# Masking the expert inputs instead of the hidden values, and thinner head-spreading matmuls, in a two-layer decoder kernel

## The chip, the cores and the metric

The kernel runs on one core of one Trainium2 chip. The metric is device time in microseconds (us) of one execution, lower is better. A core has these engines, each with a queue of its own: TensorE (PE in the profile, with its weight loads shown apart as PEld), VectorE (DVE), ScalarE (ACT), GpSimd (POOL) and SyncE (SP), which only issues DMAs here. Engines wait for each other through semaphores.

## The reference

A decoder with two layers works on 4 x 256 = 1024 tokens of width 256, in f32. Each of its six parts adds to the residual `x`. The change touches the first two parts.

```python
def _phi(z):
    return jax.nn.elu(z) + 1.0
...
# layer 0, attention: linear attention with decay, 16 heads of 16
q = _phi(to_bhtd(q)); k = _phi(to_bhtd(k)); v = to_bhtd(v)
running_kv = _decay_scan(k * v, decay, init)
running_ksum = _decay_scan(k, decay, init)
den = jnp.clip(jnp.sum(q * running_ksum, axis=-1, keepdims=True), EPS_DEN, None)
out = q * running_kv / den
out = out.transpose(0, 2, 1, 3).reshape(B, T, Hid) @ w_out
...
# the six parts in turn
x = x + _L0_attn_ref(_layernorm(x), w_qkv, w_out, decay_param)
x = x + _L0_xattn_ref(_layernorm(x), token_ids, ctx, ctx, ctx)
x = x + _L0_ffn_ref(_layernorm(x), ...)
x = x + _L1_attn_ref(_layernorm(x), ...)
x = x + _L1_xattn_ref(_layernorm(x), ctx, ...)
x = x + _L1_ffn_ref(_layernorm(x), ...)
```

The second part (`_L0_xattn_ref`) is a layer of four experts whose weights are the four slices of the context tensor. The token id picks the expert: expert e takes the ids from e*3125 up to (e+1)*3125 (the first also all below, the last also all above). With h the up-projection of a token by its expert, the part computes silu(h)*h and projects that down with the same slice.

## The kernel before

Tokens lie on partitions in 8 tiles of 128 (`NT`), or, turned, on the free axis with the width in 2 chunks of 128 (`DC`) and the tokens in 2 halves of 512 (`NH`, `HALF`). Each part of the decoder is a `Block`: every engine has its own program in it, and the next block starts when all engines have ended theirs. So the parts run one after the other, and only the loads of weights reach across.

Linear attention, `linear_attention`, prefix `a_`. After the norm, TensorE projects q, k and v, VectorE and ScalarE apply phi, VectorE runs the two scans. The product q*run_k is summed over each head by a matmul with the 0/1 matrix `head_of` (L289, output `sums`, 8 columns each, 16 of them for each chunk). VectorE clips the sums and takes the reciprocal (L400, L401, `inverse`). TensorE turns `inverse` (L299), ScalarE copies the 16 rows into `inverseT` (L351), TensorE spreads each head's value over its 16 rows of width with the 0/1 matrix `spread` (L306, 4 matmuls of 512 columns), VectorE multiplies (L408), and TensorE makes the output projection (L313), whose 8 tiles VectorE adds to `x` while it takes the statistics of the next norm (L411, L94, L96). In `spread` and `inverseT` 16 of 128 rows hold data. The others are zero, for which L236 and L241 clear the tiles on GpSimd, and L306 contracts over all 128 rows.

Into this block the keys and values of a later cross attention are slipped: 12 items (`CONTEXT_ITEMS`), each a pair of matmuls by `context(n)` (L271 or L275) and a copy out of PSUM by ScalarE (`take_context`, L339 or L342). Nine of them (`CONTEXT_FIRST`) run before the last head sums. Item 9 and one more matmul with the identity, whose result nobody reads (L293), run between the head sums and L299. Items 10 and 11 run behind the output projection.

Token experts, `token_experts`, prefix `m_`. After the norm (L111 on VectorE, turned by L135, copied by L143 into `xT`), VectorE makes four masks of 1024 tokens from the ids (L498 to L506). TensorE computes for each of the 16 groups (expert e, chunk f, half h) the up-projection of all tokens (L470), ScalarE takes the silu into `hid` (L490), VectorE multiplies by h (L511), and GpSimd multiplies by the expert's mask (L457). The down-projection (L479) sums over the four experts in PSUM, tile by tile, and starts when GpSimd has masked the last but one group.

`keep_busy(nc, bank, ident, count)` (L121) issues `count` matmuls of 512 columns with the identity whose results nobody reads (L124).

An f32 matmul shows as two MATMUL records, a turn (L135, L299) as one.

Of the kernel before, what the change touches and what calls it, by code (L numbers as in the profile page):

```python
# [11 lines left out]
ALU = mybir.AluOpType  # L12
# [3 lines left out]
P = 128  # L16
B, T, D = 4, 256, 256
N = B * T
NT = N // P
DC = D // P  # L20
# [107 lines left out]
def norm_tensor(nc, pe, ln, ident):  # L128

    for t in range(NT):  # L130
        pe.wait_ge(ln.normed, ln.tiles + t + 1)
        if t >= 2:
            pe.wait_ge(ln.copied, ln.tiles + t - 1)
        for c in range(DC):
            last = nc.tensor.transpose(ln.turned[:, t % 2, c * P:(c + 1) * P], ln.xn[:, t, c * P:(c + 1) * P], ident[:, :])  # L135
        last.then_inc(ln.turned_ready, 1)
# [41 lines left out]
def linear_attention(nc, sh, i):  # L178
    x, xT, ident, cw = sh.x, sh.xT, sh.ident, sh.cw
    with ExitStack() as ctx:  # L180
# [4 lines left out]
        decay = sb("decay", [P, DC])  # L185
        gain = sb("gain", [P, DC, N])
        head_of = sb("head_of", [P, P // HD0])
        spread = sb("spread", [P, D])
        inverse, inverseT = sb("inverse", [P, NT, DC, P // HD0]), sb("inverseT", [P, N])
        exps, relus = sb("exps", [P, 4, HALF]), sb("relus", [P, 4, HALF])  # L190
        q, k, kv = sb("q", [P, DC, N]), sb("k", [P, DC, N]), sb("kv", [P, DC, N])
        run_k, run_kv = sb("run_k", [P, DC, N]), sb("run_kv", [P, DC, N])
# [27 lines left out]
        @block.gpsimd  # L220
        def _(pool):
            nc.gpsimd.memset(sh.kv.parts[:, :, :, PARTS - 1, :], 0.0).then_inc(sh.kv.zeroed, 1)
            norm_pool(nc, pool, ln, 0)
            nc.gpsimd.memset(head_of[:, :], 1.0).then_inc(consts, 1)
            pool.wait_ge(consts, 1)
            nc.gpsimd.affine_select(out=head_of[:, :], in_=head_of[:, :], compare_op=ALU.is_ge, fill=0.0, base=0,
                                    pattern=[[-HD0, P // HD0]], channel_multiplier=1).then_inc(consts, 1)
            pool.wait_ge(consts, 2)
            nc.gpsimd.affine_select(out=head_of[:, :], in_=head_of[:, :], compare_op=ALU.is_ge, fill=0.0, base=HD0 - 1,
                                    pattern=[[HD0, P // HD0]], channel_multiplier=-1).then_inc(consts, 1)  # L230

            nc.gpsimd.memset(gain[:, :, :], 1.0).then_inc(consts, 1)
            pool.wait_ge(consts, 4)
            nc.gpsimd.memset(gain[:, :, :].rearrange("p c (b t) -> p (c b) t", t=T)[:, :, 0:1], 0.0).then_inc(consts, 1)
            pool.wait_ge(consts, 5)
            nc.gpsimd.memset(spread[:, :], 0.0).then_inc(consts, 1)  # L236
            pool.wait_ge(consts, 6)
            heads = spread[:, :].rearrange("p (h d) -> p h d", d=HD0)
            nc.gpsimd.affine_select(out=heads, in_=heads, compare_op=ALU.not_equal, fill=1.0, base=0,
                                    pattern=[[-1, HEADS0], [0, HD0]], channel_multiplier=1).then_inc(consts, 1)  # L240
            nc.gpsimd.memset(inverseT[:, :], 0.0).then_inc(consts, 1)  # L241
            for c in range(DC):
                pool.wait_ge(scanned, c + 1)
                nc.gpsimd.tensor_tensor(kv[:, c, :], q[:, c, :], run_kv[:, c, :], ALU.mult).then_inc(qkv_ready, 1)
            norm_pool(nc, pool, ln, ln.norms + 1)

        @block.tensor
        def _(pe):
# [31 lines left out]
            for c in range(DC):  # L280
# [6 lines left out]
                for t in range(NT):  # L287
# [1 line left out]
                    last = nc.tensor.matmul(sums[:, 0, at:at + P // HD0], k[:, c, t * P:(t + 1) * P], head_of[:, :],  # L289
                                            start=True, stop=True)  # L290
            last.then_inc(sums_ready, 1)
            context(CONTEXT_FIRST)
            nc.tensor.matmul(proj[:, 0, 0:D], ident[:, :], ident[:, :].rearrange("p (o n) -> p o n", o=1).broadcast_to([P, D // P, P]),  # L293
                             start=True, stop=True)
            pe.wait_ge(inverse_ready, 1)
            pe.wait_ge(cw.taken, CONTEXT_FIRST + 1)
            for t in range(NT):
                h, n = divmod(t, HALF // P)
                last = nc.tensor.transpose(ln.turned[0:HEADS0, h, n * P:(n + 1) * P],  # L299
# [8 lines left out]
            for t in range(NT):  # L308
# [4 lines left out]
                    last = nc.tensor.matmul(out[:, t % 2, 0:D], q[:, c, t * P:(t + 1) * P], w_out[:, c, :],  # L313
                                            start=(c == 0), stop=(c == DC - 1))
                last.then_inc(out_ready, 1)
            for n in range(CONTEXT_FIRST + 1, CONTEXT_ITEMS):
                context(n)

        @block.scalar
        def _(act):  # L320
# [22 lines left out]
                                         bias=cw.b_v[:, c:c + 1]).then_inc(cw.taken, 1)  # L343

            act.wait_ge(cw.loaded, CONTEXT_LOADS)
            for n in range(CONTEXT_FIRST + 1):
                take_context(n)
            act.wait_ge(consts, 8)
            for h in range(NH):
                act.wait_ge(inverse_turned, h + 1)  # L350
                nc.scalar.copy(inverseT[0:HEADS0, h * HALF:(h + 1) * HALF], ln.turned[0:HEADS0, h, :]).then_inc(inverse_copied, 1)  # L351
            for n in range(CONTEXT_FIRST + 1, CONTEXT_ITEMS):
                take_context(n)

        @block.vector
# [72 lines left out]
def token_experts(nc, sh, i):  # L428
# [3 lines left out]
    with ExitStack() as ctx:  # L432
        sb, ps, sem = scope(nc, ctx, "m0_")
        ln = norm_buffers(sb, ps, sh)
        ids, idf = sh.ids, sb("idf", [P, N])
        mask = sb("mask", [P, EXPERTS_T, N])
        hid = sb("hid", [P, EXPERTS_T, DC, N])
        up = ps("up", [P, 4, HALF])
        out = ps("out", [P, 2, HALF])
        loaded = sh.tokens_loaded  # L440
        masks_ready, hid_masked = sem("masks_ready"), sem("hid_masked")
        up_ready, silu_ready, hid_ready, out_ready, out_added = (
            sem("up_ready"), sem("silu_ready"), sem("hid_ready"), sem("out_ready"), sem("out_added"))
        groups = [(e, f, h) for e in range(EXPERTS_T) for f in range(DC) for h in range(NH)]
# [5 lines left out]

        @block.gpsimd
        def _(pool):
            for i, (e, f, h) in enumerate(groups):
                at = slice(h * HALF, (h + 1) * HALF)
                pool.wait_ge(masks_ready, e + 1)
                pool.wait_ge(hid_ready, i + 1)
                nc.gpsimd.tensor_tensor(hid[:, e, f, at], hid[:, e, f, at], mask[:, e, at], ALU.mult).then_inc(hid_masked, 1)  # L457
            norm_pool(nc, pool, ln, ln.norms + 1)

        @block.tensor  # L460
        def _(pe):
            norm_tensor(nc, pe, ln, ident)
            pe.wait_ge(loaded, 32)
            for i, (e, f, h) in enumerate(groups):
                if i < NH:
                    pe.wait_ge(ln.copied, ln.tiles + (h + 1) * NT // NH)
                if i >= 4:
                    pe.wait_ge(hid_ready, i - 3)
                for d in range(DC):
                    last = nc.tensor.matmul(up[:, i % 4, :], ctxT[:, d, e * D + f * P:e * D + (f + 1) * P],  # L470
                                            xT[:, d, h * HALF:(h + 1) * HALF], start=(d == 0), stop=(d == DC - 1))
                last.then_inc(up_ready, 1)
            for t in range(NT):
                pe.wait_ge(hid_masked, len(groups) - NH + t * P // HALF + 1)
                if t >= 2:
                    pe.wait_ge(out_added, t - 1)
                for e in range(EXPERTS_T):
                    for f in range(DC):
                        last = nc.tensor.matmul(out[:, t % 2, 0:D], hid[:, e, f, t * P:(t + 1) * P],  # L479
                                                ctxT[:, f, e * D:(e + 1) * D], start=(e == f == 0),  # L480
                                                stop=(e == EXPERTS_T - 1 and f == DC - 1))
                last.then_inc(out_ready, 1)
            keep_busy(nc, up[:, 0, :], ident, 4)
# [1729 lines left out]
```

## Time and profile before

| | |
|---|---|
| time, median of 3 runs | 1032.24 us (1029.61 to 1035.98) |
| the profiled execution | 1035.98 us, its span 1034.2 us |
| linear attention | from 6 to 72.8 us of the span |
| token experts | from 72.8 to about 137 us |
| TensorE busy over the span | 789.0 us (76%) |
| VectorE busy over the span | 737.9 us (71%) |
| ScalarE busy over the span | 502.8 us (49%) |
| GpSimd busy over the span | 547.3 us (53%) |
| mean granted clock of TensorE | 0.877 of full speed |

Shares over the whole span say little on the change, which sits in the first 137 us. There the timeline has to be read block by block. The granted clock has two levels, 1.00 (2.4 GHz) and 0.50 (1.2 GHz); values between are means over a stretch with both.

### The profile page before, as it was taken

Reading aid. Unit: us, or ns where it says so; the run is one execution under the profiler, and the core shown is the slowest. Engines: PE = TensorE matmul, PEld = TensorE weight load, DVE = VectorE, ACT = ScalarE, POOL = GpSimd, SP = SyncE. Lnnn points to the kernel's source line nnn. Section 1 sums busy time; section 2 is a strip of 40 time slices with the busy share of each in tenths; the row PEclk is TensorE's granted clock in tenths of the full one; section 3 lists DMA queues with packets and bytes.
Section 4 is the critical chain, followed back from the end, with each engine's and each line's share of the span. In section 5 each row is a group of like instructions: output and inputs, shape, how many; then the busy total and the mean of one; then the engine's idle time right before and its main releaser. Section 6 shows DMA issues by size and latency. Waiting matters only on the chain. (4 is left out here: it accounts for less than half of the span.)

```text
span 1034.2 us, 13496 instructions
## 1 busy us (share of the span) xinstructions
PE 789.0 (76%) x4641; PEld 501.4 (48%) x4641; DVE 737.9 (71%) x1285; ACT 502.8 (49%) x771; POOL 547.3 (53%) x412
## 2 busy tenths in 40 slices
PE   4989999766777777777789797677777777839980
PEld 2554844345566566655652375523333333526540
DVE  4865275499999999999824364799999994414552
ACT  2323022464664565655510463698888883115520
POOL 3206100599999989999510133187777763050005
PEclk9999999978989988989999899978766776779995
DMA  4010030000000000000043002799999995032114
GB/s 167 1 50 32 1 130 0 0 1 1 1 1 1 1 0 1 1 1 1 1 164 123 1 1 105 213 163 181 187 170 166 170 181 90 2 127 77 62 63 122
DMA packets 152547, 71.34 MB, mean 69 GB/s; under 512 B 138780, under 2 KB 148446, under 8 KB 151327
## 3 DMA queue, kind: packets, MB, share of 16 engines
q1 hardware_dynamic: 150942, 66.27, 28.6%
q0 software_dynamic: 1536, 4.20, 1.3%
q8 instruction: 38, 0.62, 0.3%
q14 instruction: 31, 0.25, 0.1%
HBM read 27.46 MB, written 9.44 MB: 36 GB/s over the span
## 5 line engine op out<-in xcount | busy, mean ns | idle before, releaser
L747 POOL TENSOR_TENSOR r_pairs<-r_side_exp 128x1035 f32<-128x1035 f32 x128 | 244.8, 1949 | 0.0
L830 ACT ACTIVATE r_w<-r_w,r_scale 128x1001 f32<-128x1001 f32 (+1 forms) x128 | 142.0, 1138 | 127.6 <-DVE r_w L910 119.8
L1628 ACT ACTIVATE c_probs<-c_scores,c_bias,c_q_scale 128x1024 int16<-128x1024 f32 x128 | 154.2, 1204 | 30.3 <-DVE c_bias L1641 21.5
L1565 POOL CAST kv_parts<-c_probs 128x1024 bf16<-128x1024 int16 x128 | 132.4, 1041 | 54.6 <-ACT c_probs L1628 54.0
L1639 DVE TENSOR_REDUCE c_neg_max<-c_scores 128x1 f32<-128x1024 f32 x128 | 155.5, 1215 | 6.3 <-PE c_scores L1578 6.1
L802 PE MATMUL r_head_sum<-ident,r_w 128*128 128x128 f32 (+1 forms) x1024 | 130.3, 287 | 33.6 <-ACT ctxT L841 14.0
L802 PEld LDWEIGHTS r_head_sum<-ident,r_w 128*128 128x128 f32 (+1 forms) x1024 | 122.6, 151 | 51.5 <-ACT r_w L830 27.5
L1578 PE MATMUL c_scores<-c_kT,c_placed 128*128 128x512 bf16 x256 | 105.1, 505 | 52.0 <-ACT c_probs L1628 48.3
L902 DVE SCALAR_TENSOR_TENSOR r_chosen<-r_pairs,r_kept,r_z 128x1024 f32<-128x1024 f32 (+1 forms) x112 | 137.4, 1272 | 2.3 <-ACT r_sims L815 2.0
L910 DVE TENSOR_TENSOR r_w<-r_pairs,r_chosen 128x1024 f32<-128x1024 f32 (+1 forms) x112 | 130.2, 1205 | 0.0
L778 PE MATMUL r_head_sum<-r_up,ctxT 128*128 128x256 f32 (+1 forms) x256 | 70.3, 442 | 23.4 <-ACT ctxT L841 23.4
L778 PEld LDWEIGHTS r_head_sum<-r_up,ctxT 128*128 128x128 f32 (+1 forms) x256 | 57.1, 226 | 35.2 <-ACT ctxT L841 25.2
L1588 PEld LDWEIGHTS c_mixed<-c_v,c_pT 128*128 128x128 bf16 x1024 | 45.4, 103 | 45.7 <-issue 24.7
L768 PE MATMUL r_z<-r_down,r_hT 128*128 128x512 f32 (+1 forms) x64 | 39.1, 744 | 32.6 <-DVE r_chosen L902 32.6
L1921 POOL DMA_INDIRECT e_row<-expert_rows,e_place x16 | 15.4, 964 | 87.8 <-DMA expert_rows<-e_made 83.2
L1578 PEld LDWEIGHTS c_scores<-c_kT,c_placed 128*128 128x128 bf16 x256 | 16.9, 105 | 81.9 <-ACT c_probs L1628 75.6
L118 POOL TENSOR_TENSOR ln_rstd<-ln_rstd,ln_minus_half 128x8 f32<-128x8 f32 x6 | 9.9, 1652 | 87.3 <-DVE ln_rstd L104 85.4
L1588 PE MATMUL c_mixed<-c_v,c_pT 128*128 128x32 bf16 x1024 | 45.6, 184 | 4.4 <-DMA c_pT<-kv_parts 4.1
L731 POOL TENSOR_TENSOR r_w<-r_pairs,r_w 128x1001 f32<-128x1001 f32 x16 | 34.3, 2142 | 14.7 <-DVE r_w L902 14.7
L768 PEld LDWEIGHTS r_z<-r_down,r_hT 128*128 128x128 f32 x64 | 13.4, 231 | 46.7 <-DVE r_chosen L902 36.0
L1108 POOL TENSOR_TENSOR b_p<-b_p,b_row_sum 128x1024 f32<-128x1024 f32 x8 | 15.2, 1897 | 32.4 <-DVE b_row_sum L1215 32.3
L715 POOL TENSOR_TENSOR r_below_max<-r_best 128x128 f32<-128x128 f32 x8 | 3.2, 405 | 53.9 <-DVE r_best L870 53.9
(301 smaller groups left out, 1456.6 us busy)
## 6 DMA issues: line engine op xcount, KB each, us to landing
sorted_rows<-b_zeros SPq DMA_DIRECT2D x1, 3072.0 KB, 19.8
e_row<-sorted_rows SPq DMA_DIRECT2D x6, 512.0 KB, 6.4
expert_rows<-e_made SPq DMA_DIRECT2D x6, 512.0 KB, 2.9
en_w<-in_w SPq DMA_DIRECT2D x1, 2992.0 KB, 11.4
ew_w<-in_w SPq DMA_DIRECT2D x1, 2992.0 KB, 12.1
ew_w_near<-in_w_near SPq DMA_DIRECT2D x1, 2176.0 KB, 20.5
r_up<-in_up SPq DMA_DIRECT2D x1, 2048.0 KB, 10.3
c_pT<-kv_parts SPq DMA_TRANSPOSE x128, 3.3
```

Of the source, the lines that this page charges most:

```text
L747: nc.gpsimd.tensor_tensor(pairs[:, v % MADE, :].rearrange("p (a b) -> p a b", b=KEYS), a.broadcast_to([P, ROWS, KEYS]), b.broadcast_to([P, ...
L768: last = nc.tensor.matmul(z[:, j, 0:hi - lo], r.hT[:, t * P:(t + 1) * P], r.down[:, lo:hi], start=True, stop=True)
L778: last = nc.tensor.matmul(head_sum[:, 0, 0:D], wT[0:n, b, :], r.up[0:n, b, :], start=(b == 0), stop=(b == PB - 1))
L802: last = nc.tensor.matmul(head_sum[0:m, b // 4, (b % 4) * P:(b % 4 + 1) * P], w[:, v % RING, b * P:b * P + m], ident[:, :], start=(h == 0 ...
L830: nc.scalar.activation(w[:, v % RING, 0:COLS[f]], w[:, v % RING, 0:COLS[f]], ACT.Silu, scale=scale[:, t % 2, h:h + 1]).then_inc(silu_done, 1)
L902: nc.vector.scalar_tensor_tensor(to, products(v), kept[:, t % 2, h, TOP - 1:TOP], flat(z[:, :, :], f), ALU.is_ge, ALU.mult).then_inc(picke ...
L910: nc.vector.tensor_tensor(w[:, v % RING, 0:COLS[f]], products(v), flat(chosen[:, (v - pool_count(v)) % 2, :, :], f), ALU.mult).then_inc(we ...
L1565: nc.gpsimd.tensor_copy(rounded[:, u % ROUNDED, :], probs[:, u % RING, :]).then_inc(rounded_ready, 1)
L1578: last = nc.tensor.matmul(scores[:, u % SCORED, n, :], placed[:, t % 2, h // 2, h % 2, :], s.kT[:, h // 2, n * HALF:(n + 1) * HALF], start ...
L1588: last = nc.tensor.matmul(mixed[:, 0, h * PAIR_C:(h + 1) * PAIR_C], pT[:, u % TURNED, n, :], s.v[:, n, h // 2 * PAIR_C:(h // 2 + 1) * PAIR ...
L1628: nc.scalar.activation(probs[:, u % RING, :], scores[:, u % SCORED, :, :].rearrange("p a b -> p (a b)"), ACT.Exp, bias=bias[:, t, h:h + 1] ...
L1639: chain.step(nc.vector.tensor_reduce(neg_max[:, t, h:h + 1], scores[:, u % SCORED, :, :].rearrange("p a b -> p (a b)"), AX.X, ALU.max, neg ...
```

## The change

Two parts. In linear attention, `spread` and `inverseT` shrink to 16 partitions, the clearing of `inverseT` goes away, L306 contracts over 16 rows, the matmul L293 is dropped, and context item 9 moves from between the head sums and L299 to behind the output projection, on TensorE and on ScalarE. In the token experts, GpSimd no longer multiplies `hid` by the mask. It multiplies the input, `own[e] = xT * mask[e]`, two instructions of 1024 columns for each expert, and TensorE takes `own[e]` as the input of the up-projection, so each expert's groups wait for its `own`. Since silu(0)*0 is 0, `hid` needs no mask, and the down-projection waits for VectorE's last product alone. Seven `keep_busy` matmuls are added on TensorE between the turns of the norm and the first up-projection.

```diff
-        spread = sb("spread", [P, D])
-        inverse, inverseT = sb("inverse", [P, NT, DC, P // HD0]), sb("inverseT", [P, N])
+        spread = sb("spread", [HEADS0, D])
+        inverse, inverseT = sb("inverse", [P, NT, DC, P // HD0]), sb("inverseT", [HEADS0, N])
...
-            nc.gpsimd.memset(inverseT[:, :], 0.0).then_inc(consts, 1)
...
             last.then_inc(sums_ready, 1)
-            context(CONTEXT_FIRST)
-            nc.tensor.matmul(proj[:, 0, 0:D], ident[:, :], ident[:, :].rearrange("p (o n) -> p o n", o=1).broadcast_to([P, D // P, P]),
-                             start=True, stop=True)
             pe.wait_ge(inverse_ready, 1)
-            pe.wait_ge(cw.taken, CONTEXT_FIRST + 1)
+            pe.wait_ge(cw.taken, CONTEXT_FIRST)
...
-            for n in range(CONTEXT_FIRST + 1, CONTEXT_ITEMS):
+            for n in range(CONTEXT_FIRST, CONTEXT_ITEMS):
                 context(n)
...
-            for n in range(CONTEXT_FIRST + 1):
+            for n in range(CONTEXT_FIRST):
                 take_context(n)
-            act.wait_ge(consts, 8)
             for h in range(NH):
                 act.wait_ge(inverse_turned, h + 1)
-                nc.scalar.copy(inverseT[0:HEADS0, h * HALF:(h + 1) * HALF], ln.turned[0:HEADS0, h, :]).then_inc(inverse_copied, 1)
-            for n in range(CONTEXT_FIRST + 1, CONTEXT_ITEMS):
+                nc.scalar.copy(inverseT[:, h * HALF:(h + 1) * HALF], ln.turned[0:HEADS0, h, :]).then_inc(inverse_copied, 1)
+            for n in range(CONTEXT_FIRST, CONTEXT_ITEMS):
                 take_context(n)
...
+        own = sb("own", [P, EXPERTS_T, DC, N])
...
         def _(pool):
-            for i, (e, f, h) in enumerate(groups):
-                at = slice(h * HALF, (h + 1) * HALF)
+            for e in range(EXPERTS_T):
                 pool.wait_ge(masks_ready, e + 1)
-                pool.wait_ge(hid_ready, i + 1)
-                nc.gpsimd.tensor_tensor(hid[:, e, f, at], hid[:, e, f, at], mask[:, e, at], ALU.mult).then_inc(hid_masked, 1)
+                pool.wait_ge(ln.copied, ln.tiles + NT)
+                for c in range(DC):
+                    last = nc.gpsimd.tensor_tensor(own[:, e, c, :], xT[:, c, :], mask[:, e, :], ALU.mult)
+                last.then_inc(own_ready, 1)
             norm_pool(nc, pool, ln, ln.norms + 1)
...
             norm_tensor(nc, pe, ln, ident)
+            keep_busy(nc, out[:, 1, :], ident, 7)
             pe.wait_ge(loaded, 32)
             for i, (e, f, h) in enumerate(groups):
-                if i < NH:
-                    pe.wait_ge(ln.copied, ln.tiles + (h + 1) * NT // NH)
+                pe.wait_ge(own_ready, e + 1)
                 if i >= 4:
                     pe.wait_ge(hid_ready, i - 3)
                 for d in range(DC):
                     last = nc.tensor.matmul(up[:, i % 4, :], ctxT[:, d, e * D + f * P:e * D + (f + 1) * P],
-                                            xT[:, d, h * HALF:(h + 1) * HALF], start=(d == 0), stop=(d == DC - 1))
+                                            own[:, e, d, h * HALF:(h + 1) * HALF], start=(d == 0), stop=(d == DC - 1))
                 last.then_inc(up_ready, 1)
+            pe.wait_ge(hid_ready, len(groups))
             for t in range(NT):
-                pe.wait_ge(hid_masked, len(groups) - NH + t * P // HALF + 1)
```

## Rows read from the trace of the kernel before

**Rows 1.** Windows: length; PE, PEld, DVE, ACT, POOL busy; granted clock; DMA share, GB/s
```profile
55.00:58.00 3.00, 2.60 (x16) 1.71 (x16) 1.25 (x2) 1.16 (x3) 0.00 (x0) 1.00 0.00 0
```

**Rows 2.** Timeline, 53 to 78 us: start, us, engine, line, [idle before <-releaser]
```profile
53.16 1.85 PE L289 MATMUL a_sums<-a_head_of,a_k 128*128 128x8 f32 x16
54.86 1.11 PE L271 MATMUL a_ln_turned<-a_w_kv,ctxT 128*128 128x256 f32 x4
55.37 0.95 DVE L401 RECIPROCAL a_inverse<-a_inverse 128x128 f32<-128x128 f32 x1
56.53 1.03 PE L299 MATMUL a_ln_turned<-ident,a_inverse 128*16 128x128 f32 x8
57.84 3.70 PE L306 MATMUL a_proj<-a_inverseT,a_spread 128*128 128x512 f32 x8 [0.28 <-ACT a_inverseT L351]
61.38 7.65 PE L313 MATMUL a_proj<-a_w_out,a_q 128*128 128x256 f32 x32
...
70.83 1.66 POOL L118 TENSOR_TENSOR ln_rstd<-ln_rstd,ln_minus_half 128x8 f32<-128x8 f32 x1 [19.48 <-DVE ln_rstd L104]
71.65 0.69 ACT L342 ACTIVATE cw_vT<-a_ln_turned,cw_b_v 128x512 f32<-128x512 f32 x1 [1.34 <-PE a_ln_turned L275]
76.67 0.70 ACT L143 COPY xT<-m_ln_turned 128x256 f32<-128x256 f32 x2 [0.26 <-PE m_ln_turned L135]
```

**Rows 3.** Windows (as rows 1) of two stretches at half clock
```profile
864.00:867.00 3.00, 0.76 (x16) 0.56 (x16) 0.00 (x0) 0.00 (x0) 0.00 (x0) 0.64 0.76 142
876.00:879.00 3.00, 3.00 (x5) 1.01 (x3) 0.00 (x0) 0.00 (x0) 0.00 (x0) 0.58 0.00 0
888.00:891.00 3.00, 3.00 (x15) 3.00 (x16) 0.00 (x0) 0.00 (x0) 0.00 (x0) 0.50 0.00 0
```

**Rows 4.** Timeline of PE, 862 to 893 us
```profile
862.89 0.37 PE L1588 MATMUL c_mixed<-c_v,c_pT 128*128 128x32 bf16 x8 [0.53 <-DMA c_pT<-kv_parts]
872.65 6.59 PE L124 MATMUL c_scores<-ident 128*128 128x512 f32 x8
885.71 6.98 PE L1805 MATMUL e_logits<-e_gate,xT 128*128 128x16 f32 x32 [0.55 <-ACT xT L143]
```

**Rows 5.** Timeline of PE: turns L135 early and later, weight loads of L259 early
```profile
11.92 1.11 PE L135 MATMUL a_ln_turned<-ident,a_ln_xn 128*128 128x128 f32 x4 [11.92 <-DVE a_ln_xn L111]
19.27 0.34 PEld L259 LDWEIGHTS a_proj<-xT,a_w_qkv 128*128 128x128 f32 x1 [0.52 <-issue]
20.13 0.34 PEld L259 LDWEIGHTS a_proj<-xT,a_w_qkv 128*128 128x128 f32 x1 [0.52 <-issue]
73.31 0.76 PE L135 MATMUL m_ln_turned<-ident,m_ln_xn 128*128 128x128 f32 x4 [1.70 <-DVE m_ln_xn L111]
```

**Rows 6.** Timeline: POOL and DVE operations that meet in the first block
```profile
12.10 2.04 DVE L111 TENSOR_SCALAR a_ln_xn<-x,ln_mv,ln_rstd 128x256 f32<-128x256 f32 x1
15.30 1.09 POOL L241 MEMSET a_inverseT<- 128x1024 f32 x1
49.00 2.35 POOL L244 TENSOR_TENSOR a_kv<-a_q,a_run_kv 128x1024 f32<-128x1024 f32 x1 [8.46 <-DVEq L395]
49.02 3.41 DVE L396 TENSOR_TENSOR a_k<-a_q,a_run_k 128x1024 f32<-128x1024 f32 x1 [0.15 <-DVE a_run_kv L393]
```

**Rows 7.** Groups by form, DVE, 75 to 82 us: count, busy us, mean ns
```profile
L506 DVE SCALAR_TENSOR_TENSOR m_mask<-m_idf,m_mask 128x1024 f32<-128x1024 f32 x2 | 2.4, 1224 | 0.1
```

**Rows 8.** Timeline, token experts: first mask, up-projection, products, down-projection
```profile
76.15 0.69 DVE L501 TENSOR_SCALAR m_mask<-m_idf 128x1024 f32<-128x1024 f32 x1
76.80 27.63 PE L470 MATMUL m_up<-xT,ctxT 128*128 128x512 f32 x64
104.22 1.26 POOL L457 TENSOR_TENSOR m_hid<-m_hid,m_mask 128x512 f32<-128x512 f32 x1 [0.45 <-DVE m_hid L511]
105.10 0.69 DVE L511 TENSOR_TENSOR m_hid<-m_up,m_hid 128x512 f32<-128x512 f32 x1 [1.02 <-ACT m_hid L490]
105.54 4.80 PE L479 MATMUL m_out<-ctxT,m_hid 128*128 128x256 f32 x21 [1.11 <-POOL m_hid L457]
```

More of the change, by code:

```diff
@@ L440, in token_experts @@
         loaded = sh.tokens_loaded
-        masks_ready, hid_masked = sem("masks_ready"), sem("hid_masked")
+        masks_ready, own_ready = sem("masks_ready"), sem("own_ready")
         up_ready, silu_ready, hid_ready, out_ready, out_added = (
```

## The prediction

> **What bounds the kernel now.** I read the page first: no engine is busy all the time, so a share over the span prices nothing here. Both edits sit in the first 137 us, and blocks follow one another, so I went through the timeline of those two blocks, with the granted clock over each stretch. What an edit adds to a block's critical chain moves everything behind it.
>
> In the tail of linear attention the chain is TensorE and short steps around it: head sums (L289, 53.16 to 54.95), the reciprocal (L401, until 56.32), the turns (L299, from 56.53), the spreading (L306, 57.84 to 61.4), the output projection (L313, from 61.38) [rows 2]. Item 9 and L293 stand where TensorE would wait for the reciprocal, so they cost the chain at most 0.1 us. The clock there is 1.00 [rows 1]. Tiles of L313 come every 1.0 us (7.65 us for eight, near enough), paced by VectorE's add and statistics. The block ends with GpSimd's power (L118, 72.49) and ScalarE's last copy (L342, 72.34) [rows 2].
>
> In the token experts TensorE is the chain: L470 is 64 records in 27.63 us, 0.43 us each, without a gap from 76.80, and L479 starts 1.11 us behind it, on GpSimd's mask [rows 8].
>
> **The change part by part: the up-projection.** It can no longer start at 76.80. The first `own` needs the first mask (76.84 [rows 8]) and all copies of `xT` (77.37 [rows 2]); then two GpSimd products of 1024 columns, 2.35 us each by L244 [rows 6]: 77.44 + 4.70 = 82.14 if nothing disturbs them. Something does. The copy of `own` runs while VectorE is still making masks. L396 shows what such a meeting does: it started 0.02 us behind L244, and took 3.41 us where its form takes 1.2, so it stood for all 2.35 us of L244 [rows 6, 7]. The single-input L111 did the same behind a GpSimd memset, 2.04 us for 256 columns, where L506 takes 1.22 for 1024 [rows 6, 7]. So the mask instructions (1.22 and 0.69 us [rows 7, 8]) and the `own` products exclude each other, and take turns. If GpSimd gets in first: own 77.44 to 79.79, one mask instruction of 1.22 to 80.95, own to 83.3. If VectorE is first: 78.7, 81.0, then 0.69, then own from 81.7 to 84.0. The bound below has no exclusion, and then the seven `keep_busy` matmuls decide: 14 records of 0.43 us behind the turns (about 76.97) are 6.0 us, until 83.0. So they are hidden in the wait. The bound above lets all the rest of the mask work (3.8 us) go ahead of the second product, 86.0. I take 83.4 to 84.1 and check what is late next. In the first order `own[1]` is done at 89.75, before TensorE wants it at 90.2, but the masks end at 90.4 and the first product L511, which frees the PSUM buffer of group 4, ends at 91.1: 1 us lost. In the second it is 84.1 with no such loss. Either way L470 ends 7.3 us later (bounds +6.2 and +9.2). Later `own` tiles are ahead: 4.7 us of GpSimd for 6.9 us of TensorE, and L457 (1.26 us for 512 columns) and L511 (0.69) did not hold each other up, as L511 reads PSUM [rows 8].
>
> The Trainium skill, SBUF — State Buffer, section "SBUF: two separate sides", says that GpSimd and a VectorE instruction in a 2-port mode or with two SBUF inputs hold one port pair exclusively for a whole instruction, the loser waiting. The trace agrees (3.41 against 1.22 us). Without that rule the start would be 83.0 and the sum 0.7 us less.
>
> The down-projection now waits for VectorE's last product instead of GpSimd's last but one: 105.10 + 0.69 = 105.79 against 105.54 [rows 8], with the issue +0.3 us. GpSimd's 16 products there are saved but were beside the chain.
>
> **The moved item.** Its four records take about 0.9 us of TensorE (1.11 with the drain [rows 2]), now ahead of items 10 and 11 at the block's end. The last L342 ends 0.9 later, 73.25, beyond L118 at 72.49: +0.75 us, less 0.1 for L293 out of the way of L299: +0.65. Behind this wait stands the next block on every engine.
>
> **The memset.** L241 (15.30, 1.09 us) lay across two of VectorE's L111 [rows 6]. Without it they end about 0.7 us sooner. But TensorE's turns and ScalarE's copies go at their own pace there (the next pair of turns could start within 0.1 us of when it did), so I take 0, with 0.7 us of gain as the other bound.
>
> **The clock.** L306 over 16 rows has the same columns, so at the same clock the same time. The question is the clock. From 53.16 on, the changed program gives TensorE only: 16 matmuls of 8 columns, 1.5 us of nothing, 8 turns into 16 rows, a wait, and 16-row matmuls, until 61. The nearest rows: from 862 to 865 TensorE had 32-column matmuls with gaps of 0.5 and 1 us and the clock fell to 0.50 at about 864.8 (mean 0.64 of the 864 to 867 window) [rows 3, 4]. And 6.98 us of back-to-back 16-column matmuls (L1805) ran entirely at half clock, although busy 3.00 of 3.00 us, without bringing it back [rows 3, 4]. So records of small shape do not hold the clock, however busy the row looks. For few rows instead of few columns this trace has no clean case; I take the same, by that nearest case. I take it that the clock falls at 55 to 58 us, in the middle of the wait.
>
> Price: the turns and the first copy, by four L135 in 1.11 instead of 0.76 us [rows 5], +0.35. L306: weight loads at half clock came every 0.86 us (19.27, 20.13 [rows 5]) against 0.43 per record of L470 [rows 8], 8 x 0.43 = +3.4, so L313 starts at about 65.1. Full-size work has to bring the clock back. Between 872.65 and 878.5 (the 0.58 of the window to 879 is 2.5 us at half) 5.9 us of L124 did [rows 3, 4]; as the other bound I let half of that do, 2.9 us. I take 4.6, nearer to the row. With that, L313 runs at half clock until 69.7. There a tile takes 4 x 0.43 = 1.7 us instead of 1.0, so 2.7 tiles cost +1.9. Together +5.65 (bounds 0, if it doesn't fall, and +6.2, if the return takes 5.9 us).
>
> **Sum.** 7.3 + 0.3 + 0.65 + 5.65 = 13.9 us. The profiled execution gives 1035.98 + 13.9 = 1049.9. It lies 3.7 us above the median, whose spread is 6.4 us; against the median it is 1032.24 + 13.9 = 1046.1, +1.35%, which I predict. Nothing behind takes the shift up: each later block starts with the end of the one before it.
>
> **Rivals.**
> - The clock holds in linear attention. For: it has held in the stretch around L289 to L299 so far, where the 8-column sums and the 16-column turns already are, with one item between [rows 1, 2]. Against: [rows 3, 4]. It gives 7.3 + 0.3 + 0.65 = 8.25, so 1040.5 us.
> - It falls, but 16-row matmuls count like full ones. Then it comes back inside L306, 2.9 to 5.9 us behind 58.2, half of that lost: 0.35 + 2.2 instead of 5.65, so 10.8 and 1043.0 us. For: L306's columns and busy time are full. Against: small shapes in the rows above.
> - No exclusion, or the opposite bound, in the `own` start: 1.1 less or 1.9 more, 1045.0 or 1048.0.
> - Not slower: the clock in the later blocks. It is at 0.50 again and again between 200 and 930 us (mean 0.877 over all), and where it falls depends on how gaps lie in time. The runs of before differ by 6.4 us without any edit. A shift of all later blocks could spare some of those falls. It decides only from 14 us on (8 us if the first clock holds), more than the whole spread, so it is unlikely. Time: 1046.1 - 14 = 1032, at most.
>
> The Trainium skill, TensorE: Matmul & The Clock Gate, section "Part 4: PE-mode transpose", says that a transpose doesn't count as busy for the clock gate as a matmul does. That speaks for the fall, as eight turns stand in the stretch, and would raise its chance only; no row of this trace has turns alone behind a full clock for long enough to test it.
>
> **How the numbers follow.** Fall with slow return 0.55; fall with early return 0.15; clock holds 0.25; later blocks pay all back 0.02; something larger (a clock fall in the token experts too, at the wait behind `keep_busy`) 0.03. The bounds of `own` shift each by -1.1 to +1.9, the memset by up to -0.7. The case of a held clock with low bounds is 1032.24 + 8.25 - 1.1 - 0.7 = 1038.7; the likeliest with high bounds is 1046.1 + 1.9 + 0.75 = 1048.8, and a median of few runs adds 1 us: 1038 to 1050. One per cent, about what a measurement of this kernel can tell from no change, is 1042.6: faster 0.02, within 0.31 (the held clock, a third of the early return), slower 0.67.
>
> **What would show it.** Right: windows of 55 to 70 us with a granted clock near 0.50 and L306 at about 6.9 instead of 3.70 us; L342's last copy behind L118; L244-like products of `own` of 2.35 us alternating with stretched mask instructions (3.5 us for 1.2); L470 starting 6.6 to 7.3 us behind the last copy of `xT` less 0.6, and still 27.6 us long, perhaps with 1 us of wait at group 4; the gap to L479 at 1.4 us. Wrong: a clock of 1.00 throughout, `own` products above 2.5 us, L470 waiting for a later `own`, or the first L259 starting earlier in the span by the memset's 0.7 us.

## The result, and the profile after

The changed kernel takes 1050.38 us (median of 4 runs, 1047.57 to 1050.86) against 1032.59 us (4 runs, 1029.61 to 1035.98): ratio 1.0153, 95% interval 1.0127 to 1.0180, that is 13 to 19 us more. Measured once more (below, under "The size once more") the ratio was 1.0154 (1.0131 to 1.0178). The two medians of four runs lie further apart than the ratio says, 17.8 us. Eleven executions of the changed kernel are on record, of which one, 1061.80 us, is of a slower kind that several kernels here show now and then; the ten others have a median of 1048.6 us, 16.0 above before. Predicted were 1046.1 us, +13.9 us, inside 1038 to 1050: the median of four is 0.4 us above that range, the median of ten and the time by the ratio (1048.0 us, from the 1032.24 of before) are inside.

TensorE's clock first. The windows of the kernel after, with the columns of [rows 1]; the fall lies at 55.7 us and the return at 69.3 us:

```profile
53.00:56.00 3.00, 1.87 (x17) 1.75 (x15) 1.06 (x2) 0.69 (x1) 0.00 (x0) 0.94 0.00 0
58.00:61.00 3.00, 3.00 (x5) 1.40 (x5) 0.69 (x1) 0.57 (x1) 0.00 (x0) 0.50 0.00 0
61.00:65.00 4.00, 4.00 (x5) 1.09 (x4) 1.38 (x2) 0.00 (x0) 0.00 (x0) 0.50 0.00 0
65.00:69.00 4.00, 4.00 (x10) 3.12 (x10) 1.54 (x3) 0.00 (x0) 0.00 (x0) 0.50 0.00 0
69.00:73.00 4.00, 4.00 (x17) 2.95 (x17) 3.60 (x12) 0.00 (x0) 0.00 (x0) 0.96 0.00 0
```

TensorE reads as busy in all four stretches from 58 us on. The busy share says nothing of the clock; at half clock 4 us hold 5 or 10 records.

The timeline of the kernel after, linear attention and the start of the token experts (L288, L295, L302, L309, L270 are L289, L299, L306, L313, L271 of before; L453 makes `own`, L467 is L470, L476 is L479, L508 is L511):

```profile
53.02 1.85 PE L288 MATMUL a_sums<-a_head_of,a_k 128*128 128x8 f32 x16
56.24 1.87 PE L295 MATMUL a_ln_turned<-ident,a_inverse 128*16 128x128 f32 x8 [1.37 <-DVE a_inverse L396]
58.04 7.19 PE L302 MATMUL a_proj<-a_inverseT,a_spread 16*128 16x512 f32 x8
65.16 9.66 PE L309 MATMUL a_proj<-a_w_out,a_q 128*128 128x256 f32 x32
74.65 1.89 PE L270 MATMUL a_ln_turned<-a_w_kv,ctxT 128*128 128x256 f32 x8
...
78.30 0.69 ACT L338 ACTIVATE cw_vT<-a_ln_turned,cw_b_v 128x512 f32<-128x512 f32 x1 [1.35 <-PE a_ln_turned L274]
79.30 2.67 DVE L111 TENSOR_SCALAR m_ln_xn<-x,ln_mv,ln_rstd 128x256 f32<-128x256 f32 x8 [2.77 <-PEq L180]
...
83.25 6.17 PE L124 MATMUL m_out<-ident 128*128 128x512 f32 x14
83.93 1.23 DVE L503 SCALAR_TENSOR_TENSOR m_mask<-m_idf,m_mask 128x1024 f32<-128x1024 f32 x1
83.97 3.40 POOL L453 TENSOR_TENSOR m_own<-xT,m_mask 128x1024 f32<-128x1024 f32 x1 [5.71 <-ACT xT L143]
85.08 2.84 DVE L502 TENSOR_SCALAR m_mask<-m_idf 128x1024 f32<-128x1024 f32 x1
87.95 3.25 DVE L503 SCALAR_TENSOR_TENSOR m_mask<-m_idf,m_mask 128x1024 f32<-128x1024 f32 x1
90.27 27.70 PE L467 MATMUL m_up<-m_own,ctxT 128*128 128x512 f32 x64 [0.85 <-POOL m_own L453]
119.39 0.92 PE L476 MATMUL m_out<-ctxT,m_hid 128*128 128x256 f32 x3 [1.41 <-DVE m_hid L508]
```

The first L111 of the token experts in the kernel before:

```profile
72.84 2.67 DVE L111 TENSOR_SCALAR m_ln_xn<-x,ln_mv,ln_rstd 128x256 f32<-128x256 f32 x8 [2.09 <-PEq L180]
```

Against [rows 2] the spreading matmuls went from 3.70 to 7.19 us and the output projection from 7.65 to 9.66. Against [rows 8] the up-projection is as long as before (27.70 us) but starts 10.97 us behind the block's first L111 instead of 3.96. The mask instructions that took 0.69 and 1.22 us [rows 7, 8] take 2.84 and 3.25: each waits until a product of GpSimd ends.

The blocks in all profiles, each from its own first norm instruction (L111) to the next one's, attention from the start of its second head sums, all in us; "retrieval" holds two blocks, "router, experts" ends at the start of the last instruction that writes `e_made`:

| kernel | second head sums start at | rest of attention | token experts | retrieval | block attention | cross attention | router, experts | span |
|---|---|---|---|---|---|---|---|---|
| before | 53.2 | 19.7 | 64.3 | 391.7 | 108.7 | 242.0 | 124.3 | 1034.2 |
| after | 53.0 | 26.3 | 71.7 | 391.2 | 108.7 | 242.4 | 120.6 | 1044.2 |
| after, again | 53.9 | 26.6 | 71.7 | 391.8 | 108.7 | 242.4 | 120.5 | 1045.9 |
| attention part alone | 53.0 | 26.2 | 64.3 | 391.8 | 108.7 | 242.2 | 124.1 | 1040.7 |
| experts part alone | 52.9 | 19.7 | 71.7 | 394.4 | 108.7 | 242.4 | 120.4 | 1040.6 |
| thin rows alone | 54.2 | 23.0 | 64.3 | 388.0 | 125.8 | 239.7 | 124.3 | 1049.7 |
| item moved alone | 53.2 | 21.2 | 65.4 | 389.1 | 108.7 | 240.0 | 122.5 | 1030.5 |
| no L293 | 54.5 | 19.7 | 66.8 | 393.8 | 108.7 | 240.1 | 122.5 | 1036.3 |
| 64 rows | 54.3 | 19.9 | 64.3 | 392.2 | 126.2 | 241.9 | 124.4 | 1053.5 |
| masks first | 54.2 | 19.7 | 75.6 | 391.1 | 108.7 | 242.2 | 120.5 | 1042.5 |
| no keep_busy | 53.6 | 19.7 | 73.3 | 390.0 | 108.5 | 240.2 | 122.5 | 1038.1 |
| first own ahead | 53.8 | 19.7 | 72.6 | 394.3 | 108.8 | 242.3 | 120.4 | 1042.1 |
| two fillers | 54.1 | 19.7 | 64.3 | 388.0 | 125.8 | 239.8 | 120.9 | 1043.6 |
| no tail filler | 53.6 | 19.7 | 64.3 | 391.8 | 108.7 | 238.5 | 124.7 | 1031.7 |

The third block starts at 151.0 instead of 137.2 us: +13.8 us. By the end of the profile only 10.0 are left, since the router's block is 3.8 us shorter. Its 16-column matmuls took 7.0 us in the profile of before, at half clock, and 3.8 in that of after. The block is short (120.4 to 120.6) in all five profiles that have the experts part together with its filler matmuls, 122.5 without those fillers, and 122.5 to 124.7 in the profiles without the experts part, but for the 120.9 of the run with fillers in that block. So it may be the change that moves the clock's fall there; no run shows why.

### The profile page after: what moved, and what is told of

Read it like the earlier page. It is cut to its first block and busy times, and to the rows that moved or that the text cites. A ratio compares the mean times of both kernels' runs of the same rounds, so it can differ in the third digit from the quotient of the medians.

```text
span 1044.2 us, 13504 instructions
## 1 busy us (share of the span) xinstructions
PE 798.3 (76%) x4653; PEld 502.2 (48%) x4653; DVE 743.4 (71%) x1285; ACT 502.9 (48%) x771; POOL 547.2 (52%) x403
## 5 line engine op out<-in xcount | busy, mean ns | idle before, releaser
L1562 POOL CAST kv_parts<-c_probs 128x1024 bf16<-128x1024 int16 x128 | 132.4, 1041 | 54.5 <-ACT c_probs L1625 53.3
L1575 PEld LDWEIGHTS c_scores<-c_kT,c_placed 128*128 128x128 bf16 x256 | 17.1, 106 | 79.6 <-ACT c_probs L1625 73.3
L712 POOL TENSOR_TENSOR r_below_max<-r_best 128x128 f32<-128x128 f32 x8 | 3.3, 408 | 53.9 <-DVE r_best L867 53.9
```

What stands on the lines that cost most here:

```text
L1562: nc.gpsimd.tensor_copy(rounded[:, u % ROUNDED, :], probs[:, u % RING, :]).then_inc(rounded_ready, 1)
L1575: last = nc.tensor.matmul(scores[:, u % SCORED, n, :], placed[:, t % 2, h // 2, h % 2, :], s.kT[:, h // 2, n * HALF:(n + 1) * HALF], start ...
```

## The experiments

**Only the attention part, and only the experts part.** The kernel before with one of the two functions of the kernel after.

> The kernel before with the whole linear-attention part of the change and none of the token-experts part. The changed kernel has its next block start at 79.3 instead of 72.8. If the two parts add up, this one gives +6.5 us there and about +6.5 us (0.6%) in time, with the clock at 0.50 from about 56 to 69 us. Rival (the stage with the routing near 880 us, where the profiles of before and after differ by 3.9 us the other way, belongs to the change and not to where the clock stands by chance): this part or the next shows a fixed -3.9 us there in every run.

> The kernel before with only the token-experts part of the change. Theory: first up-projection 7.0 us later than 76.8, set by the two products of own and one or two mask instructions they take turns with, the up-projection 27.6 us long as before, the gap to the down-projection 0.3 us longer, the block 7.3 us longer, time +7.3 us (0.7%). Rival (the clock falls in this block when it was full at its start): up-projection records at the slow pitch, over 9 us.

Measured: ratio 1.0057 (1.0020 to 1.0093) and 1.0059 (1.0027 to 1.0091). The profiles give the parts better than the times do: attention 26.2 instead of 19.7 us, +6.6 before rounding, and token experts 71.7 instead of 64.3, +7.4. Each part costs alone what it costs in the changed kernel, and no clock fall came in the experts' block. The router's rival was not refuted: that block is 3.9 us shorter with the experts part alone, and nearly as long as before with the attention part alone.

**Thin rows alone, and the item moved alone.**

```diff
-        spread = sb("spread", [P, D])
-        inverse, inverseT = ..., sb("inverseT", [P, N])
+        spread = sb("spread", [HEADS0, D])
+        inverse, inverseT = ..., sb("inverseT", [HEADS0, N])
...
-            nc.gpsimd.memset(inverseT[:, :], 0.0).then_inc(consts, 1)
...
-            act.wait_ge(consts, 8)
```

> The kernel before with only the 16-partition spread and inverseT (and without clearing inverseT); item 9 and the extra identity matmul stay where they were. Theory (few rows do not hold the clock, as small shapes do not): between the item at about 55.8 us and the output projection TensorE has nothing of full size, so the granted clock falls to 0.50 between 56 and 61 us, part of the spreading matmuls runs at the slow pitch, and the next block starts 3 to 6 us later than 72.8. Rival (16-row matmuls of 512 columns count as full ones): the clock stays 1.00, the spreading matmuls take 3.7 us, the next block starts at 72.7 to 72.8, time unchanged within 0.3%.

```diff
-            context(CONTEXT_FIRST)
-            nc.tensor.matmul(proj[:, 0, 0:D], ident[:, :], ...)
...
-            for n in range(CONTEXT_FIRST + 1, CONTEXT_ITEMS):
+            for n in range(CONTEXT_FIRST, CONTEXT_ITEMS):
```

> The kernel before with only context item 9 moved behind the output projection and the extra identity matmul dropped; spread and inverseT keep 128 rows. Theory: the clock falls at 55 to 58 us in the wait for the reciprocal all the same, but the full-size spreading matmuls bring it back while they run or just after, so the block ends 2.5 to 4 us later than before (0.65 for the moved item, 0.35 for the turns, 1.5 to 3 for the half-speed part). Rival A (the thin rows alone made the clock fall): clock 1.00 throughout, block end +0.65 us. Rival B (rows do not matter): the same +6.5 us as both edits together, with the clock at 0.50 until about 69 us.

The thin rows alone, first a row of the timeline, then the windows:

```profile
58.84 4.84 PE L305 MATMUL a_proj<-a_inverseT,a_spread 16*128 16x512 f32 x8 [0.23 <-ACT a_inverseT L349]
```

```profile
58.80:61.10 2.30, 2.25 (x6) 1.03 (x7) 0.93 (x2) 0.47 (x1) 0.00 (x0) 1.00 0.00 0
61.10:63.60 2.50, 2.50 (x4) 0.51 (x2) 1.14 (x2) 0.00 (x0) 0.00 (x0) 0.53 0.00 0
63.60:68.20 4.60, 4.60 (x12) 3.68 (x12) 2.20 (x5) 0.00 (x0) 0.00 (x0) 0.51 0.00 0
```

The item moved alone, timeline and then windows:

```profile
56.41 1.87 PE L296 MATMUL a_ln_turned<-ident,a_inverse 128*16 128x128 f32 x8 [1.37 <-DVE a_inverse L398]
58.16 4.32 PE L303 MATMUL a_proj<-a_inverseT,a_spread 128*128 128x512 f32 x8
```

```profile
56.00:59.40 3.40, 2.98 (x10) 1.63 (x11) 0.36 (x1) 1.15 (x2) 0.00 (x0) 0.50 0.00 0
59.40:62.30 2.90, 2.90 (x7) 1.24 (x7) 2.03 (x3) 0.00 (x0) 0.00 (x0) 0.99 0.00 0
```

With the item in place the clock is still 1.00 when the 16-row matmuls begin, and falls at 61.3 us while they run back to back; it costs 3.3 us (23.0 against 19.7). With the item gone but 128 rows, it falls at 56.0 and is back at 59.4, inside the spreading matmuls, which take 4.32 us; it costs 1.6 us, less than the 2.5 to 4 expected, because the return came 1.3 us after full-size work began. Together the two edits cost 6.6 us, more than 3.3 + 1.6: the early fall needs the missing item, the late return the thin rows. The changed kernel gets both. Each of the two runs has one profile; the pair of both edits has three, which agree (26.2 to 26.6 us). The times, 0.9995 (0.9956 to 1.0035) and 1.0005 (0.9956 to 1.0053), can't tell effects of this size.

**How much full-size work, how many rows.** Without L293 alone, and with 64 partitions for `spread` and `inverseT` (`[P // 2, D]`, `[P // 2, N]`).

> The kernel before without the one extra identity matmul behind item 9 (0.45 us of full-size work); item 9 stays where it was, all rows stay 128. It asks how much of the full-size work in that wait is needed. Theory (the item alone, 0.9 us, with the full-size spreading matmuls right behind, is enough): clock 1.00 to the block's end, next block start 19.6 us behind the start of the second head sums, as before (19.7). Rival (each bit of it is needed): the clock falls near 56 to 58 us and the next block starts 21 to 22 us behind them, as with the item moved (21.2).

> The kernel before with spread and inverseT on 64 partitions instead of 128 (16 with data, 48 cleared); item 9 and the extra matmul stay. One size changed against the 16-row run, where the clock fell at 61.0 us inside the spreading matmuls and the next block started 23.0 us behind the start of the second head sums instead of 19.7. Theory A (64 rows count about half, and with the item that is enough): clock 1.00, 19.7 us. Theory B (only nearly all rows count): a fall between 57 and 62 us and 21 to 23.5 us.

Both kept the clock at 1.00 through attention (19.7 and 19.9 us), so L293 was not needed in that profile, and 64 rows were enough. Each is one execution. The whole time of the 64-row kernel, 1055.52 us, has another cause, in block attention (last section). Without L293 the clock fell later, in the norm's turns of the next block at 75.6 us: 66.8 us for it instead of 64.3. The clock's windows show it, with the columns of [rows 1]:

```profile
59.00:64.00 5.00, 4.81 (x14) 2.77 (x15) 2.97 (x5) 0.62 (x2) 0.00 (x0) 1.00 0.00 0
74.00:76.00 2.00, 1.12 (x6) 0.76 (x7) 1.82 (x6) 0.69 (x2) 0.00 (x0) 0.89 0.46 90
```

and for 64 rows, over the spreading matmuls:

```profile
59.00:62.60 3.60, 3.59 (x8) 1.42 (x8) 2.08 (x3) 0.44 (x1) 0.00 (x0) 1.00 0.00 0
```

The run with the item moved lost its clock in the same norm (65.4 for the block).

**The masks out of the way.** The experts part alone, with GpSimd waiting for all four masks:

```diff
-                pool.wait_ge(masks_ready, e + 1)
+                pool.wait_ge(masks_ready, EXPERTS_T)
```

> The token-experts part alone, with GpSimd waiting for all four masks before its first product, so that VectorE's mask instructions and GpSimd's products never meet. Theory (they exclude each other for a whole instruction): every mask instruction is back at 0.69 or 1.22 us (2.84 and 3.24 us in the run where they meet), every product of own at 2.35 to 2.57 us, none at 3.4; the first product starts at the end of the masks, 8.3 us behind the start of the block's first L111, and the first up-projection about 13.3 us behind it, against 11.0 where they meet and 4.0 in the kernel before. With 3.2 us more of idle TensorE behind the seven filler matmuls the clock may fall too. Rival (the long mask instructions have another cause, such as reading what TensorE or ScalarE use): they stay long.

The mask instructions and the products of `own` in that run, seen from the mask's buffer: the instructions that write or read it, with count, duration in ns as min/median/max, and first and last start:

```profile
L458 POOL TENSOR_TENSOR m_own<-xT,m_mask x8: 2340/2351/2362, 82.3 to 98.4; 128x1024 f32<-128x1024 f32 x8
L507 DVE TENSOR_SCALAR m_mask<-m_idf x2: 685/686/687, 77.8 to 79.7; 128x1024 f32<-128x1024 f32 x2
L508 DVE SCALAR_TENSOR_TENSOR m_mask<-m_idf,m_mask x2: 1225/1226/1226, 78.5 to 80.4; 128x1024 f32<-128x1024 f32 x2
```

and from the same views of `own` and of `hid` in the kernel after:

```profile
L453 POOL TENSOR_TENSOR m_own<-xT,m_mask x8: 2357/2583/3402, 84.0 to 103.1; 128x1024 f32<-128x1024 f32 x8
L508 DVE TENSOR_TENSOR m_hid<-m_up,m_hid x16: 677/692/693, 93.9 to 118.6; 128x512 f32<-128x512 f32 x16
```

Apart, everything takes its own time, 2.34 to 2.36, 0.69 and 1.23 us. Meeting, a product takes up to 3.40 and a mask instruction up to 3.25. VectorE's products of `hid` (L508), which read one input from PSUM, TensorE's output memory, kept their 0.69 us beside the products of `own`. The first up-projection starts 13.2 us behind the first L111, as expected, and the clock did fall in the longer wait, at 88.2 us, so the block takes 75.6 us:

```profile
88.00:92.00 4.00, 4.00 (x7) 1.66 (x6) 0.69 (x1) 0.60 (x1) 4.00 (x3) 0.57 0.00 0
```

**The first product ahead of the second mask.** VectorE waits for `own[0]` before it goes on with the masks:

```diff
+                    if e == 1:
+                        dve.wait_ge(own_ready, 1)
```

> The token-experts part alone, with VectorE waiting for GpSimd's first two products of own before it makes the second mask; the later masks and products still meet. It takes the meeting out of the way of the first up-projection only. Theory (GpSimd's first product lost 1.05 us to a mask instruction, and the second 0.7 us): both take 2.35 us and are done 4.7 us behind the last copy of xT, so the first up-projection starts 9.9 to 10.1 us behind the block's first L111, where the seven filler matmuls end, instead of 11.0; the later own tiles are still ahead of TensorE (6.9 us for each expert). The up-projection may then wait up to 1 us at its fifth group for the first product in VectorE's late queue. Rival (the start is set by something else than those two products): 11.0 again.

The timelines of GpSimd and TensorE:

```profile
78.20 4.65 POOL L458 TENSOR_TENSOR m_own<-xT,m_mask 128x1024 f32<-128x1024 f32 x2 [5.04 <-ACT xT L143]
83.49 7.03 PE L472 MATMUL m_up<-m_own,ctxT 128*128 128x512 f32 x16
92.23 4.10 PE L472 MATMUL m_up<-m_own,ctxT 128*128 128x512 f32 x9 [1.71 <-DVE m_hid L515]
```

The two products take 4.65 us, and the up-projection starts 10.0 us behind the first L111 instead of 11.0. Then the masks are late, VectorE's first product of `hid` with them, and TensorE waits 1.71 us at its fifth group for the PSUM buffer, where up to 1 us was expected. The block takes 72.6 us, 0.9 more. The exclusion costs its microseconds in either order, once at the start and once behind.

**Without the seven filler matmuls.** The experts part alone, without `keep_busy` ahead of the up-projection.

> The token-experts part alone without its seven filler matmuls. Theory: TensorE is idle for 6.9 us between the turns and the first up-projection, the clock falls there, and the up-projection starts at the same time (11.0 us behind the block's first L111) but runs at the slow pitch for 3 to 6 us, so that its end is 1.5 to 3 us later than with the filler. Rival (the filler is worth nothing): same start, same 27.1 us from the first to the last record.

The up-projection in the timeline of TensorE, and the windows around its start:

```profile
84.23 17.31 PE L471 MATMUL m_up<-m_own,ctxT 128*128 128x512 f32 x36 [6.83 <-POOL m_own L458]
```

```profile
81.00:84.00 3.00, 0.00 (x0) 0.00 (x0) 2.97 (x2) 0.00 (x0) 3.00 (x2) 0.50 0.00 0
84.00:87.50 3.50, 3.27 (x4) 1.51 (x5) 3.50 (x2) 0.00 (x0) 3.50 (x3) 0.50 0.00 0
87.50:90.00 2.50, 2.50 (x7) 1.14 (x6) 1.10 (x2) 1.04 (x2) 2.50 (x1) 1.00 0.00 0
```

The start is the same (10.95 us behind the first L111), the clock falls in the idle 6.83 us (mean 0.92 from 79 to 81 us, 0.50 from 81 on) and is back at 87.5, and the block takes 73.3 instead of 71.7 us. So the filler is hidden and worth 1.6 us.

**The size once more.**

> The changed kernel once more, in more rounds, to settle the size. The steps of the sum, read off its first profile, give +13.8 us up to the third block; the medians differed by 17.8 us. Theory: the fixed cost is 13.8 us, and the rest is where the clock happens to fall in later blocks, which differs from execution to execution (the router's 16-column matmuls took 3.8 to 7.0 us in ten profiles), so in more rounds the ratio goes to 1.0134 (+13.8 us) and the second profile again has its third block 13.5 to 14.5 us later than 137.2, once the start of the second head sums is subtracted. Rival: there is a further fixed cost behind the third block of about 4 us, ratio 1.016 to 1.018, visible as the same excess in one of the later blocks in both profiles.

Ratio 1.0154 (1.0131 to 1.0178), not 1.0134. The second profile has the fixed cost again (26.6 and 71.7 us; third block 14.3 us later against the head sums), and of the later blocks only cross attention is longer in both profiles than in that of before, by 0.4 us. The 13.8 us up to the third block (1.0134) lie inside the interval, near its lower end, but the whole spans of the profiles differ by less, 10.0 and 11.7 us, since the router's block is shorter. The medians differ by 15.6 to 17.8 us. So the theory's 1.0134 is only just inside the interval, the excess that the rival asked for is in no block of the profiles, and where the executions without a profile take the other 4 us or more stays open.

**Two attempts at a faster kernel.** Fillers where the clock was seen to fall, and the four fillers at the end of cross attention taken away:

```diff
                 context(n)
+            keep_busy(nc, sums[:, 0, :], ident, 1)
...
+            keep_busy(nc, rank[:, 0, :], ident, 2)
             norm_tensor(nc, pe, ln, ident)
```

> An attempt at a faster kernel: the kernel before with one filler matmul behind the last context item of linear attention (TensorE idle there for 1.7 us ahead of the next block's turns; the clock fell in those turns in 2 of 10 profiles, at 2.5 us each) and two at the start of the router's block (idle 1.5 us; its turns and 16-column matmuls ran at half clock in 4 of 10 profiles and partly in 3). Theory: the router's matmuls take 3.8 to 5 us, never 7.0, time 1 to 2 us below before (ratio 0.998 to 0.999). Rival: the fillers delay the turns, or their own half-speed time eats the gain: ratio 1.000 or above.

```diff
-            keep_busy(nc, scores[:, 0, 0, :], ident, 4)
```

> The other way round: the kernel before without the four filler matmuls at the end of cross attention, which took 5.1 to 6.7 us in ten profiles because they start at half clock, and end the block there. Theory: the block ends about 2 to 3.3 us sooner, at GpSimd's power instead of at the fillers, but the router's block always runs at half clock (turns 4.3 us, 16-column matmuls 7.0 us), so the sum is between -3 and +1 us, ratio 0.997 to 1.001. Rival (the fillers pay for themselves): ratio above 1.001.

Ratios 1.0001 (0.9984 to 1.0018) and 1.0000 (0.9971 to 1.0028). The profiles show the trades: with the fillers the router's 16-column matmuls took 3.9 us and its block 120.9, as expected, but the time did not fall; without the tail fillers cross attention ended 3.5 us sooner than before (238.5) and the router's matmuls took 7.0 us. Neither beats the kernel before; for the two fillers the rival held, and the other run lies inside the -3 to +1 us expected.

## Where the prediction was right, and where it was off

- **Half clock in attention, +5.65 predicted.** Shown, +6.1 for the three terms. Turns and copy, start of L299 to start of L306, 1.31 to 1.80 us: +0.49 for 0.35. Spreading, start to start, 3.54 to 7.12: +3.6 for 3.4. Output projection, to the first item behind it, 7.49 to 9.49: +2.0 for 1.9. The return came 4.2 us into it, where 4.6 was taken. In the two other profiles with both edits it came 4.1 and 5.2 us into it, with the thin rows alone 4.5, and 1.3 us into the full-size work with the item moved alone. So 4.6, a choice between 2.9 and 5.9, was close in part by luck. The head sums to the turns became 0.15 us shorter, for 0.1.
- **That 16-row matmuls do not hold the clock.** The prediction had no clean case and took it by the nearest one, small shapes. The run with thin rows alone shows it, the one with full rows shows the contrast; the rival of a return inside the spreading matmuls is what happened with 128 rows, not with 16. The rival of a held clock fell.
- **The moved item, +0.75.** From the start of the first item behind the projection to the next block 3.97 became 4.65 us, +0.7.
- **The memset, 0 taken.** VectorE's last L111 of the first norm starts at 15.7 instead of 16.5 us, about the 0.7 us named, and the first L259 (L258 of after) stands 6.4 us behind the first turn in both, so the gain was hidden, as taken. The second head sums start at 53.02 instead of 53.16; with 52.9 to 54.5 us over all profiles, that difference is no more than the scatter.
- **The start of the up-projection, +7.3.** +7.0. VectorE was first, GpSimd's first product took 3.40 us (1.05 of wait), and there was no wait at the fifth group, as worked out for that order. The wait at that group came in the other order, when `own[0]` was put first. One of the prediction's own signs of being wrong, a product of `own` above 2.5 us, was seen: four of the eight took 2.79 to 3.40 us. It was a bad sign to name, since the prediction's own second order has GpSimd wait for a mask instruction. Two numbers beside the sum don't fit it: the start without exclusion, 83.0, is 1.1 us below 84.1, as the rival says, and not 0.7; and the 0.75 in the upper bound is 0.55 by the clock's own bound (6.2 less 5.65).
- **The down-projection, +0.3.** 28.74 to 29.12 us from start to start: +0.4.
- **Sum.** 13.8 up to the third block for 13.9.
- **"Nothing behind takes the shift up."** Not so in the profiles: in both of the changed kernel the router's block is shorter, by 3.8 and 3.9 us, a part of what the rival "later blocks" named. It is less than the shift, and in the medians it can't be seen.
- **The step that was off most** is the comparison of the profile's sum with medians, and with it the range: "a median of few runs adds 1 us". The medians differ by 17.8 us, with all ten executions by 16.0, in the later runs by 15.6. The later blocks alone move by 6.4 us (retrieval, 388.0 to 394.4) and 4.3 us (router, 120.4 to 124.7) between profiles, and both medians come from a few draws of that. By hindsight a fair range would have reached some 2 us higher, to 1052; that is an estimate from the median of four.

The rule of the Trainium skill, "SBUF — State Buffer", section "SBUF: two separate sides", that was weighed is exclusive use of the shared port pair for a whole instruction. The trace agrees, to about 0.15 us, wherever a mask instruction and a product met: a mask instruction of 0.69 us took 2.84, a product of 2.35 us took 3.40, and with the meetings taken away both were back at their own time.

## What to carry to other kernels

In this kernel a short or thin stretch on TensorE had to be judged by what its matmuls are, not by the busy share: 16-row matmuls of 512 columns, busy all the time, ran 7 us at half clock without getting it back, while zero rows beside them cost nothing. When work moves to GpSimd ahead of a chain, look at what VectorE does at that moment; whole instructions add up in whichever order they come. And before two medians a few microseconds apart are explained by an edit, the same blocks should be compared in several profiles.

## What the hardware showed that was not expected

In three of the fourteen profiles (thin rows alone, 64 rows, two fillers) block attention took 125.8 to 126.2 us instead of 108.7. Its 64- and 65-row projections, which none of the edits touches, ran at half clock there but for about the first ten of 48. Two groups of matmuls of the thin-rows run (count, busy us, mean ns):

```profile
L1038 PE MATMUL b_acc<-b_qk,b_w_qk 64*128 64x512 f32 x32 | 20.1, 984 | 1.0 <-DVE b_qh L1072 1.0
L1045 PE MATMUL b_acc<-b_w_v,b_v 65*128 65x512 f32 x16 | 14.0, 1071 | 0.0
```

and two of its windows, the first at the block's start and the second over the 65-row matmuls:

```profile
530.00:535.00 5.00, 3.81 (x16) 1.96 (x16) 3.28 (x8) 2.55 (x7) 2.11 (x5) 0.73 0.98 270
579.00:593.00 14.00, 14.00 (x17) 5.06 (x16) 0.75 (x1) 4.09 (x7) 0.00 (x0) 0.50 0.00 0
```

against the same 65-row matmuls in the kernel before:

```profile
571.00:578.40 7.40, 7.40 (x17) 2.46 (x16) 0.89 (x2) 4.10 (x7) 0.00 (x0) 1.00 0.00 0
```

The clock fell at 563.0 us, some 5 us into these matmuls, and came back at 600.6. So 64 rows, which held the clock in eleven profiles and in the spreading matmuls of the 64-row kernel, lost it in three and then did not win it back in 37 us of nearly gapless work. In these three profiles, and in no other, the clock had also fallen within 6 us of the block's start, for 3.4 or 6.8 us, and come back before. Whether that is a cause or a companion is open. What tips it was not tried; padding these projections to 128 rows is the experiment that is left.
